# Scores moved behind the second query of the next step, x loaded block by block, and the second step's cosine products on VectorE

## What was changed

Three parts. The scores of step n no longer stand at the end of the turn before, behind the context products, but after the second of the four queries of row group 0 of step n+1; they still stand alone at the very end. The four loads of x, issued together at the start, are now issued one in each of the first four steps, and VectorE waits for each block where it first adds to it. In the second step all four cosine products of the queries are VectorE's, where GpSimd had three of them; with this come changes in the order of ScalarE (one conversion of wo stands later, and the exponentials of step 0 stand ahead of two copies of queries) and of TensorE in the first step.

```diff
+            def load_xT(b):
+                here = (slice(None), slice(None), slice(b * BLOCK, (b + 1) * BLOCK))
+                sp.dma_start(acc[:, :].rearrange("p (k n) -> p k n", k=KT)[here], a["xT"][here]).then_inc(acc_in, 16)
...
             load_wo(0)
-            for b in range(BLOCKS):
-                here = (slice(None), slice(None), slice(b * BLOCK, (b + 1) * BLOCK))
-                sp.dma_start(acc[:, :].rearrange("p (k n) -> p k n", k=KT)[here], a["xT"][here]).then_inc(acc_in, 16)
+            load_xT(0)
             swap_k(1)
             for n in range(STEPS - 1):
                 turn_k(n + 1)
+                if n < BLOCKS - 1:
+                    load_xT(n + 1)
...
             def sine_q(n, h):
 
-                if n == 0:
-                    pool.wait_ge(q_cos_dve, h + 1)
+                if n < 2:
+                    pool.wait_ge(q_cos_dve, REP * n + h + 1)
                 elif h == DVE_HEAD:
-                    pool.wait_ge(q_cos_dve, REP + n)
+                    pool.wait_ge(q_cos_dve, 2 * REP + n - 1)
                 else:
-                    pool.wait_ge(q_cos, (REP - 1) * (n - 1) + h + (h < DVE_HEAD))
+                    pool.wait_ge(q_cos, (REP - 1) * (n - 2) + h + (h < DVE_HEAD))
...
             add_k(1)
-            cosine_q(1, 0)
             sine_q(1, 0)
+            sine_q(1, 1)
             softmax_norm(0)
-            for h in range(1, REP):
-                if h != DVE_HEAD:
-                    cosine_q(1, h)
-                sine_q(1, h)
+            sine_q(1, 2)
+            sine_q(1, 3)
             take_qk(1, C_Q)
...
                     take_q(n + 1, 2)
                     take_q(n + 1, 3)
-                    if new_wo:
-                        take_wo(n, 1)
...
                     copy_v(0)
-                    for h in range(REP - 1):
-                        take_q(1, h)
+                    take_q(1, 0)
+                    take_q(1, 1)
                     exps(0)
-                    take_q(1, REP - 1)
+                    take_q(1, 2)
+                    take_q(1, 3)
...
                     rescale_v(n + 1, kt)
-                    if new_wo and kt == 1:
-                        take_wo(n, 2)
+                    if new_wo and kt < 2:
+                        take_wo(n, kt + 1)
...
                 turn_scores(n)
+                if 0 < n <= BLOCKS:
+                    dve.wait_ge(acc_in, 16 * n)
                 add(0)
                 softmax_max(n)
                 if n == 0:
-                    cosine_q(1, DVE_HEAD)
+                    cosine_q(1, 0)
+                    cosine_q(1, 1)
                 add(1, 2, 3)
                 softmax_sum(n)
                 softmax_reciprocal(n)
+                if n == 0:
+                    cosine_q(1, 2)
+                    cosine_q(1, 3)
...
                     for h in range(REP):
                         take_wo(0, h)
-                    dve.wait_ge(acc_in, 16 * BLOCKS)
...
                 scores(0)
+                query(1, 0, 3)
+                query(1, 1, 3)
                 turn_values(0)
-                for h in range(REP):
-                    query(1, h, 3)
+                query(1, 2, 3)
+                query(1, 3, 3)
...
                 for h in range(REP):
                     pe.wait_ge(ctx_ok, BPT * (n - 1) + h + 1)
                     query(n + 1, h, 0)
+                    if h == 1:
+                        scores(n)
                 pe.wait_ge(ctx_ok, BPT * n)
...
                 context_of(n)
-                scores(n + 1)
...
             last = STEPS - 1
+            scores(last)
             pe.wait_ge(ctx_ok, BPT * last)
```

## The program it belongs to

```python
q = _dequant_matmul(hidden_states, qw_q, scales_q).reshape(b, s, NH, HD).transpose(0, 2, 1, 3)
k = _dequant_matmul(hidden_states, qw_k, scales_k).reshape(b, s, NKV, HD).transpose(0, 2, 1, 3)
v = _dequant_matmul(hidden_states, qw_v, scales_v).reshape(b, s, NKV, HD).transpose(0, 2, 1, 3)
cos, sin = _rope_tables(s, hidden_states.dtype)
q = _apply_rope(q, cos, sin)
k = _apply_rope(k, cos, sin)
...
scores = jnp.einsum('bhqd,bhkd->bhqk', q, k) / math.sqrt(HD)
scores = jnp.where(causal[None, None], scores, jnp.finfo(scores.dtype).min)
attn = jax.nn.softmax(scores.astype(jnp.float32), axis=-1).astype(q.dtype)
ctx = jnp.einsum('bhqk,bhkd->bhqd', attn, v)
ctx = ctx.transpose(0, 2, 1, 3).reshape(b, s, NH * HD)
return _dequant_matmul(ctx, qw_o, scales_o)
```

## Baseline

| | us |
|---|---|
| median of 3 runs | 928.1 |
| lowest and highest | 926.09, 929.31 |
| the profiled execution, its own time | 925.68 |
| its span in the trace | 923.9 |

### Its profile

One profiled execution on the slowest core, in us unless ns is written; L12 is line 12 of the kernel. 1 busy time (PEld: TensorE's weight loads), 2 busy tenths in 40 slices (PEclk: granted clock), 3 DMA queues, 4 the chain that ended last, 5 costly groups with the idle time before them and its releaser, 6 DMA issues.

```text
span 923.9 us, 17867 instructions
## 1 busy us (share of the span) xinstructions
PE 885.2 (96%) x6779; PEld 680.0 (74%) x6779; DVE 639.3 (69%) x968; ACT 668.4 (72%) x1120; POOL 582.4 (63%) x478
## 2 busy tenths in 40 slices
PE   6999499999999999999999999999999999899997
PEld 2445288878887888788878887887888787667776
DVE  1633278878888888888888887888888778545222
ACT  2467478888888888888888888888888887453432
POOL 0304687778677868777777788778877666412211
PEclk9999699999999999999999999999999999999999
DMA  8955221212121212121311212121211113101112
GB/s 311 383 215 194 91 64 30 82 35 70 24 81 36 70 23 81 35 78 30 89 49 43 72 44 70 24 81 35 70 23 24 24 31 114 46 1 46 34 36 69
DMA packets 34055, 68.36 MB, mean 74 GB/s; under 512 B 4865, under 2 KB 14089, under 8 KB 30514
## 3 DMA queue, kind: packets, MB, share of 16 engines
q1 hardware_dynamic: 33970, 67.22, 23.4%
HBM read 46.23 MB, written 4.19 MB: 55 GB/s over the span
## 4 chain that ended last, share of the span: by engine, by line
PE 65%; POOL 21%; issue 6%; ACT 5%; DVE 2%; SPq 1%; DMA 1%; POOLq 0%; ACTq 0%; DVEq 0%
PE bank L1077 13%; PE bank L1078 12%; POOL work L360 11%; POOL work L350 9%; PE bank L1120 7%; PE bank L1121 7%; PE bank L1004 6%; PE bank L1049 4%; PE bank L1144 4%; PE bank L1010 3%; PE bank L1146 3%; ACT work L548 2%; PE bank L1271 2%; PE bank L1131 1%; PE bank L1252 1%
## 5 line engine op out<-in xcount | busy, mean ns | idle before, releaser
L908 DVE SCALAR_TENSOR_TENSOR acc<-bank,wo_scale,acc 128x512 f32<-128x512 f32 x512 | 369.9, 740 | 83.6 <-PE bank L1121 81.6
L1077 PE MATMUL bank<-hT_hi,w 128*128 128x512 f32 x640 | 260.4, 407 | 14.5 <-ACT bank L555 14.3
L539 ACT ACTIVATE bank<-bank,scale 128x512 f32<-128x512 f32 x384 | 237.3, 663 | 43.1 <-PE bank L1078 35.3
L1078 PE MATMUL bank<-hT_lo,w 128*128 128x512 f32 x640 | 250.8, 392 | 0.0
L1120 PE MATMUL bank<-ctx_hi,wo 128*128 128x512 f32 x512 | 202.6, 396 | 1.0 <-DVE acc L908 0.6
L1121 PE MATMUL bank<-ctx_lo,wo 128*128 128x512 f32 x512 | 200.2, 391 | 0.0
L360 POOL TENSOR_TENSOR work<-work,con 128x512 f32<-128x512 f32 x128 | 174.2, 1373 | 9.4 <-DVE work L861 2.2
L1077 PEld LDWEIGHTS bank<-hT_hi,w 128*128 128x128 f32 x640 | 120.4, 188 | 60.4 <-ACT bank L555 25.3
L350 POOL TENSOR_TENSOR work<-work,con 128x512 f32<-128x512 f32 x93 | 120.1, 1292 | 51.5 <-ACT work L548 51.5
L1078 PEld LDWEIGHTS bank<-hT_lo,w 128*128 128x128 f32 x640 | 120.8, 189 | 21.2
L1120 PEld LDWEIGHTS bank<-ctx_hi,wo 128*128 128x128 f32 x512 | 96.3, 188 | 28.3 <-DVE acc L908 7.2
(11 more groups left out here) (112 smaller groups left out, 1200.7 us busy)
## 6 DMA issues: line engine op xcount, KB each, us to landing
acc<-in_x_taps SPq DMA_DIRECT2D x12, 1040.0 KB, 7.6
w<-in_qw SPq DMA_DIRECT2D x48, 256.0 KB, 4.1
work<-plain_k SPq DMA_DIRECT2D x64, 128.0 KB, 2.3
work<-work SPq DMA_DIRECT2D x64, 128.0 KB, 2.3
wo_land<-in_wo SPq DMA_DIRECT2D x8, 1024.0 KB, 5.1
wo_land<-in_x_taps SPq DMA_DIRECT2D x4, 1040.0 KB, 6.9
acc<-in_xT SPq DMA_DIRECT2D x4, 1024.0 KB, 11.4
out_x<-acc SPq DMA_DIRECT2D x16, 256.0 KB, 2.9
```

The source lines that it names most:

```text
L539: nc.scalar.activation(q_bank[h][:, :], q_bank[h][:, :], ACT.Copy, scale=scale_of(n // BLOCKS, C_Q + h, kt)).then_inc(q_scaled, 1)
L908: nc.vector.scalar_tensor_tensor(out=at, in0=(s_bank, v_bank)[k % 2][:, :], scalar=wo_scale[:, bass.ds(g * PARTS + KT * h + k, 1)], in1=at ...
L1077: nc.tensor.matmul(dst[:, :], at, hi, start=kt == 0, stop=False, skip_group_check=kt > 0)
L1078: return nc.tensor.matmul(dst[:, :], at, lo, start=False, stop=True, skip_group_check=kt > 0)
```

## Expected

The prediction took TensorE to bound the kernel where the change acts. It summed 928 + 51 (uncovered drain) - 5 (GpSimd wait) - 3 (wo) - 13.5 (start) = 957 us, with a range of 946 to 967.

## Timing with the edit

The edit cost 3.9% of the run time.

| | before | after |
|---|---|---|
| median, us | 928.09 | 964.11 (963.79 to 964.6, 4 runs) |
| ratio to before | 1 | 1.0391 (95%: 1.0372 to 1.041) |
| span of the profiled execution, us | 923.9 | 962.1 |

The kernel is slower by 3.9%. The first view is the page of after: busy time by engine, then the slices and the clock.

The account below looks back on a forecast made before the run.

Parts of the forecast that it names:

- TensorE bounds the steps, so a gap in its stream counts in full: In the steps: TensorE issues in nearly all of a step's about 22.2 us, so any gap in its stream counts in full.
- The size of a step's loss: Queries behind the context products: first waits 1.5 us, second about 0.2 us more; 1.7 us a step, 30 steps, +51 us.
- The scores no longer wait for GpSimd: Scores in the steps: their wait for GpSimd's last sine product goes, 0.7 us in four steps, 5 us over all.
- The 0.7 us in four steps: Scores' wait for GpSimd's last sine product, claimed to go: 0.7 us in four steps, 5 us over all.
- ScalarE's conversion of wo one place later: ScalarE's conversion of wo, later by one place in seven steps: worth perhaps 3 us.
- The start: GpSimd's 10.65 us wait for keys and the second step's 2.48 us scores wait shrink; with low-clock matmuls, 13.5 us gained.
- The further 3.5 us: At the start: some 2.5 us from the second step's scores waiting for GpSimd, about 1 us of matmuls at low clock.
- The sum: Whole kernel: 928 + 51 - 5 - 3 - 13.5 = 957 us.
- The way to the other side: If other waits in the step give way equally, only the start counts: about 915 us; chance of faster 0.05.

## Afterwards

### Why the prediction was right in its direction and range, and which terms were mis-sized

**The main cause.** The kernel went from 928.1 to 964.1 us because TensorE now stands idle while the four query banks are emptied. Behind the context products, ScalarE's and VectorE's copies of the first bank take until the first query may start, 1.45 us later. Before, the scores, which need none of these banks, filled that time. With the scores put back there and everything else of the change kept, a step fell from 23.91 to 22.14 us and the kernel to 912.7 us; with the scores moved and nothing else, the kernel before went to 977.8 us, with the same 43.5 us of waits for VectorE's copy in 30 places. With half of the scores put back into the gap, the step was 22.99 us and the kernel took 936.2 us; as these scores also ended 0.88 us earlier, that alone does not tell the gap from the lateness of the scores. With all of them behind the first query instead of the second they ended 0.60 us earlier, the first query still waited its 1.45 us, and the step was only 0.16 us shorter. So it is the uncovered gap, not the lateness.

**TensorE bounds the steps, so a gap in its stream counts in full: right.** The 1.77 us of a step that the scores' place costs are the 1.45 us of the wait and some 0.3 us of smaller gaps: the second query also waits for its part of the copies, and the scores have a gap of their own on entry. With the scores after the first query the step was 0.16 us shorter.

The Trainium skill, page "TensorE: Matmul & The Clock Gate", states under "Architectural detail: the array is 16× 32×32, not 1× 128×128" that TensorE's queue may pull weight loads ahead of matmuls in flight, and under "The mechanism" that matmuls start and end in program order. The trace agrees with the order: in one step of the change, the scores' last operand was ready at 224.26 us, and yet they began at 226.95, behind the two queries that had waited until 225.69.

**The size of a step's loss: 1.7 us, times 30, +51 us was forecast; 1.77 us, +51 us in 29 steps, was measured.** The first query's wait was put at 1.5 us and measured 1.45. The thirtieth place, in the second step, cost nothing: from the transposition of the values in the first step to the one in the second it is 22.21 us with the scores behind the second query (91.95 to 114.16) and 22.22 with them put back (91.78 to 114.00). With them back, TensorE waits there for VectorE instead, which converts the output weights wo and then begins its additions:

```profile
112.05 0.50 PE L1126 MATMUL bank<-ctx_hi,wo 128*128 128x512 f32 x1 [1.62 <-DVE acc L909]
```

**The scores no longer wait for GpSimd, -5 us: the step that failed.** The 0.7 us in four steps (three waits) were read off the weight loads' row, and here a weight load waited while the matmuls before it still ran. In the timeline of before, the scores began 1.10 us after the context products' start where they did not wait (294.11 against 293.01), and 1.24 us where they did:

```profile
136.81 1.17 PE L1131 MATMUL bank<-work,v_sb 32*128 32x128 f32 x32
138.05 0.45 PE L1144 MATMUL bank<-work 128*32 128x128 f32 x8
```

TensorE itself lost 0.14 us in such a step, not the 0.2 to 0.3 of the row. That is about 3 us in the 22 such steps of the 29, and not 5. In the change the scores have a gap on entry that is at least as long (in the same step as above, the second query starts at 226.29 and would take 0.45 us, the scores start at 226.95). No separate gain is left, and 1.77 us is the whole difference.

**ScalarE's conversion of wo one place later, -3 us: right.** A step with a new wo took 22.70 us before and 22.13 with the scores put back. Over the 29 steps that is 22.27 against 22.14 us, 3.8 us. No run moved that conversion alone, so that it is this edit is read from the length of these steps.

**The start, -13.5 us: too large.** The keys queued behind four blocks of x were the right cause: with only the loads of x issued block by block, GpSimd's wait fell from 10.65 to 1.13 us, the stretch between the first two steps' transpositions of the values by 10.4 us, and the kernel took 917.1 us. The further 3.5 us, for three cosine products fewer on GpSimd and a low clock, did not come: the whole change shortens this stretch by 10.8 us, 0.4 more. GpSimd was indeed done sooner, but TensorE then met VectorE, busy with the conversion of wo (the row above is of that stretch, with the scores put back). The granted clock of the stretch from 92 to 116 us rose from 0.67 to 0.93 as TensorE's pause of 11.35 us became one of about 3.4 us; its effect is part of the 10.4 and 10.8.

The Trainium skill, page "DMA: Bandwidth & Descriptors", section "Queues, rings and completion order", says that each DMA engine takes the descriptors of a ring, the pieces of the transfers queued to it, in order. The trace agrees: the swap of the keys, two transfers of 128 KB, was used by GpSimd 13.7 us after its issue at 85.64 with 4 MB of x issued just ahead of it, and 4.3 us after its issue at 87.02 with 1 MB.

**The sum.** Forecast: +51 - 5 - 3 - 13.5 = +29.5, 957 us. By the spans: +51 - 3.8 - 10.8, and the 1.5 us up to the first step's transposition of the values, nearly all of them older than anything the change touches, +38 us in the trace and +36 in the medians. The two terms that were too hopeful, 5 us and nearly 3 us, come to about the distance from 957 to 964; the smaller differences, 0.8 us more from wo, the 1.5 us and the 2 us between trace and medians, nearly cancel.

**The way to the other side, 915 us, if the new waits were absorbed by others giving way: it did not happen.** With the scores put back the stretch of two steps from 136.13 to 180.36 us shows TensorE busy for 44.09 of 44.23 us; there was next to nothing to give way.

### What to carry to other kernels

Before moving work out of a place, ask what that work was hiding there: independent work between a product and the reuse of its bank is worth as much of the emptying of that bank as it covers, here 1.77 us a step for scores that take 1.9. Take a wait of TensorE from the starts of its matmuls. The row of the weight loads overstated one here (0.2 to 0.3 us where the matmul came 0.14 later), and the row of the matmuls hid another: with the scores after the fourth query it has 0.7 us of waits for VectorE's additions in the whole span, where one output product in every step came 0.3 us late. When another engine is to be relieved at the start, look which engine TensorE meets next. A short transfer that the critical chain waits for belongs ahead of bulk loads that are needed only later; that part alone made this kernel 1.1% faster, and all but the move of the scores 1.5%.

### What was not expected of the hardware

With the scores after the fourth query the step grew by 0.71 us, where 0.33 was expected; VectorE, which takes the scores ahead of its additions, held an output product up by 0.3 us in each step through a full bank. In this kernel, late scores cost nothing until the first bank behind them was full, and then they added to the other waits.
